# The last step's second layer puts tokens on the partitions, on top of transposed sums

### What does this kernel compute?

```python
h = gelu(x @ ew1[e] + eb1[e])                 # 256 -> 1024
out += w_be[:, e] * mask[e] * (h @ ew2[e] + eb2[e])   # 1024 -> 256, for two picked experts
x = x + out + (gelu(x @ sw1 + sb1) @ sw2 + sb2)       # shared expert
# second block: rows and columns change places by reshape
E = x.reshape(b, 256, 1024)
w = weight * y[:, None, :] / sqrt(256)
w = w * rsqrt(sum(w * w) + 1e-8)
x = x + einsum('boi,bil->bol', w, E).reshape(b, 1024, 256)
```

### What does the change do?

In the last step (T_LAST = 11) the second layer has h as the stationary operand, so that the tokens come out on the partitions. The banks it adds to are first filled with the transposed `acc` of the last group, by products with the identity (`turn_last`, at chunk 1 of the step). The coefficients are multiplied into h while it is split (`scale_high` on ScalarE, `scale_low` on VectorE). The last `add_step` is gone, and parts 3 and 4 are replaced by `mix_last` and the loops beside it. The hidden banks are a ring of two instead of four in this step. Some hooks lie one chunk or more later: the logits from (2, 0) to (2, 1), `turn` of parts 0 and 1 from chunk 4 to chunk 5, their `conv` from chunk 7 to chunk 0 of the next step. The last store is issued by ScalarE. In the diff, the declarations of the new semaphores are left out.

```diff
--- before.py
+++ after.py
@@ -47,7 +47,12 @@
 T_LAST = len(STEPS) - 1
 
 
-PARTS = [(0, 0, RH, 6), (0, RH, RH, 7), (1, 0, RH, 10), (1, RH, 1, T_LAST), (1, RH + 1, 1, T_LAST)]
+
+PARTS = [(0, 0, RH, 6), (0, RH, RH, 7), (1, 0, RH, 10)]
+
+
+LAST = [(r, oc) for r in range(RH) for oc in range(DC)]
+LAST_BY_SP, LAST_BY_ACT = LAST[:-1], LAST[-1]
 
 H_RING, HID_RING, G_RING = 4, 4, 3
 WARM_UPS = 10
@@ -197,6 +202,12 @@
         rows_copied = sem("rows_copied")
...
@@ -211,19 +222,33 @@
         LAST_STEP_OF_BUFFER = {2: 4, 3: 6, 4: 8}
 
         def t_bank(k, ic):
-            return {0: mlp[1], 1: mlp[0], 2: mlp[0], 3: mlp[0], 4: hid[2:]}[k][ic]
+            return {0: mlp[1], 1: mlp[0], 2: mlp[0]}[k][ic]
 
         def t_all(k, ic):
             return t_bank(k, ic)[:, 0:PARTS[k][2] * D]
 
-        def conv_bank(k, oc):
-            return {3: hid[oc], 4: mlp[1][oc]}[k] if k > 2 else t_bank(k, oc)
+
+        def last_rows(r, ic):
+            return (mlp[1] if r == 0 else hid[2:])[ic][:, 0:D]
+
+        def last_conv(r, oc):
+            return (hid if r == 0 else mlp[0])[oc][:, 0:D]
+
+
+        def hid_bank(n):
+            return hid[n % (HID_RING if n < HC * T_LAST else 2)]
+
+        def last_cols(r):
+            return slice(r * D, (r + 1) * D)
 
         def in_rows(r, rs):
             return slice(r % RH * D, (r % RH + rs) * D)
 
         def cols(tile, g, c, r, rs, i0, i1):
             return tile[:, g, c].rearrange("p (r i) -> p r i", r=RH)[:, r:r + rs, i0:i1]
+
+        def of_block(tile, i0, i1):
+            return tile.rearrange("p (r i) -> p r i", r=RH)[:, :, i0:i1]
 
         def of_small(name, pattern=None, parts=P, **sizes):
             at = sm[0:parts, SMALL_AT[name]]
@@ -270,7 +295,11 @@
                     sp.wait_ge(y_ready, DC * k + oc + 1)
                     sp.dma_start(out[b, oc, :, r * D:(r + rs) * D],
                                  acc[:, 2 * b + r // RH, oc, in_rows(r, rs)]).then_inc(stored, 16)
-            sp.wait_ge(stored, 16 * DC * len(PARTS))
+            for m, (r, oc) in enumerate(LAST_BY_SP):
+                sp.wait_ge(y_ready, DC * len(PARTS) + m + 1)
+                sp.dma_start(out[B - 1, oc, :, (RH + r) * D:(RH + r + 1) * D],
+                             acc[:, GROUPS - 1, oc, last_cols(r)]).then_inc(stored, 16)
+            sp.wait_ge(stored, 16 * DC * (len(PARTS) + RH))
 
         @block.gpsimd
         def _(pool):
@@ -428,6 +457,15 @@
                     last = nc.scalar.activation(w2_hi[:, u, q], w2_raw[:, q], ACT.Copy)
                 last.then_inc(w_hi_ready, 1)
 
+            def scale_high(n):
+                act.wait_ge(gelu_ready, n + 1)
+                act.wait_ge(h_used, n - H_RING + 1)
+                for s, _, _, i0, i1 in pieces(1):
+                    k = (SLOTS - 1) * SEG + s
+                    last = nc.scalar.activation(of_block(h_hi[:, n % H_RING], i0, i1), of_block(gelu[:, n % G_RING], i0, i1),
+                                                ACT.Copy, scale=coef[:, B - 1, k:k + 1])
+                last.then_inc(h_scaled, 1)
+
             high_x(0)
             high_w1(1)
             high_w1(2)
@@ -435,7 +473,7 @@
             after = {(0, 0): [(high_w1, 3), (high_w2, 0)], (0, 1): [(high_w1, 4)], (0, 2): [(high_w2, 1)],
                      (0, 3): [(high_w2, 2)], (0, 4): [(high_x, 1)], (0, 5): [(high_w2, 3)],
                      (1, 0): [(high_x, 2)], (1, 3): [(high_x, 3)],
-                     (8, 4): [(copy_rows, 0)], (9, 4): [(copy_rows, 1)], (11, 5): [(copy_rows, 2)]}
+                     (8, 5): [(copy_rows, 0)], (9, 5): [(copy_rows, 1)], (11, 5): [(copy_rows, 2)]}
 
             for t, (u, h) in enumerate(STEPS):
                 load, b = UNITS[u]
@@ -449,8 +487,10 @@
                     if j == 0 and load:
                         act.wait_ge(b1_landed, 16 * load)
                     by = b1[:, load, j:j + 1] if load else of_small("sb1")[:, j:j + 1]
-                    nc.scalar.activation(gelu[:, n % G_RING], hid[n % HID_RING][:], ACT.Gelu_apprx_tanh,
+                    nc.scalar.activation(gelu[:, n % G_RING], hid_bank(n)[:], ACT.Gelu_apprx_tanh,
                                          bias=by).then_inc(gelu_ready, 1)
+                    if t == T_LAST:
+                        scale_high(n)
                     for load_n, chunk in HIGH_FROM.items():
                         if chunk <= n < chunk + HC:
                             high_weights(load_n, n - chunk)
@@ -459,8 +499,19 @@
                             add_biases(batch, n - block_from)
                     for what, arg in after.get((t, j), []):
                         what(arg)
-            copy_rows(3)
-            copy_rows(4)
+            for r in range(RH):
+                act.wait_ge(last_rows_ready[r], 1)
+                for c in range(IC):
+                    nc.scalar.activation(rows_hi[:, c, last_cols(r)], last_rows(r, c), ACT.Copy).then_inc(last_hi_ready, 1)
+                if r == 0:
+                    act.wait_ge(y_ready, DC * len(PARTS))
+                for c in range(IC):
+                    act.wait_ge(last_lo_ready, IC * r + c + 1)
+                    nc.scalar.activation(rows[:, c, last_cols(r)], last_rows(r, c), ACT.Copy).then_inc(last_rows_copied, 1)
+            act.wait_ge(y_ready, DC * (len(PARTS) + RH))
+            r, oc = LAST_BY_ACT
+            act.dma_start(out[B - 1, oc, :, (RH + r) * D:(RH + r + 1) * D],
+                          acc[:, GROUPS - 1, oc, last_cols(r)]).then_inc(stored, 16)
 
         @block.vector
         def _(dve):
@@ -545,7 +596,7 @@
                 dve.wait_ge(rows_copied, IC * (k + 1))
                 for c in range(DC):
                     dve.wait_ge(conv_ready, DC * k + c + 1)
-                    v.scalar_tensor_tensor(out=acc[:, 2 * b + r // RH, c, at], in0=conv_bank(k, c)[:, 0:rs * D],
+                    v.scalar_tensor_tensor(out=acc[:, 2 * b + r // RH, c, at], in0=t_bank(k, c)[:, 0:rs * D],
                                            scalar=norm[:, b * DC + c:b * DC + c + 1], in1=rows[:, c, at],
                                            op0=ALU.mult, op1=ALU.add).then_inc(y_ready, 1)
 
@@ -598,6 +649,16 @@
                 else:
                     v.tensor_tensor(w2_lo[:, u, q], w2_raw[:, q], w2_hi[:, u, q], ALU.subtract).then_inc(w2_ready, 1)
 
+
+            def scale_low(n):
+                dve.wait_ge(h_scaled, n - HC * T_LAST + 1)
+                for s, _, _, i0, i1 in pieces(1):
+                    k = (SLOTS - 1) * SEG + s
+                    last = v.scalar_tensor_tensor(out=of_block(h_lo[:, n % H_RING], i0, i1),
+                                                  in0=of_block(gelu[:, n % G_RING], i0, i1), scalar=coef[:, B - 1, k:k + 1],
+                                                  in1=of_block(h_hi[:, n % H_RING], i0, i1), op0=ALU.mult, op1=ALU.subtract)
+                last.then_inc(h_ready, 1)
+
             v.memset(run_sum[:], 0.0).then_inc(dve_step, 1)
             chain[0] += 1
             a, z = W1_CHUNKS[0]
@@ -612,22 +673,25 @@
                      (0, 4): [(low_w2, 2)], (0, 5): [(low_x, 1)], (0, 7): [(low_w2, 3)],
                      (1, 0): [(sum_tokens, 0)], (1, 1): [(sum_tokens, 1)], (1, 4): [(silu_of_cond, 0), (low_x, 2)],
                      (1, 5): [(sum_tokens, 2)], (1, 6): [(low_x, 3)], (1, 7): [(sum_tokens, 3)],
-                     (2, 0): [(copy_logits, 0)], (2, 4): [(pick_top, 0)], (3, 0): [(copy_coef, 0)],
+                     (2, 1): [(copy_logits, 0)], (2, 4): [(pick_top, 0)], (3, 0): [(copy_coef, 0)],
                      (4, 4): [(scale_mod, 0)], (4, 5): [(high_mod, 0)], (4, 6): [(low_mod, 0)],
                      (4, 7): [(low_mod, 1)], (5, 5): [(sum_norm, 0)],
-                     (8, 4): [(low_rows, 0)], (8, 7): [(add_rows, 0)], (9, 4): [(low_rows, 1)], (9, 7): [(add_rows, 1)],
+                     (8, 5): [(low_rows, 0)], (9, 0): [(add_rows, 0)], (9, 5): [(low_rows, 1)], (10, 0): [(add_rows, 1)],
                      (11, 5): [(low_rows, 2)], (11, 7): [(add_rows, 2)]}
 
             for t in range(len(STEPS)):
                 for j in range(HC):
                     n = HC * t + j
-                    if n >= H_RING:
-                        dve.wait_ge(h_used, n - H_RING + 1)
-                    dve.wait_ge(gelu_ready, n + 1)
-                    v.tensor_copy(h_hi[:, n % H_RING], gelu[:, n % G_RING]).then_inc(h_hi_ready, 1)
-                    dve.wait_ge(h_hi_ready, n + 1)
-                    v.tensor_tensor(h_lo[:, n % H_RING], gelu[:, n % G_RING], h_hi[:, n % H_RING],
-                                    ALU.subtract).then_inc(h_ready, 1)
+                    if t == T_LAST:
+                        scale_low(n)
+                    else:
+                        if n >= H_RING:
+                            dve.wait_ge(h_used, n - H_RING + 1)
+                        dve.wait_ge(gelu_ready, n + 1)
+                        v.tensor_copy(h_hi[:, n % H_RING], gelu[:, n % G_RING]).then_inc(h_hi_ready, 1)
```

(104 more changed lines are left out.)

### What did one profiled run look like?

One profiled execution on the slowest core, in us unless ns is written; L12 is line 12 of the kernel. 1 busy time (PEld: TensorE's weight loads), 2 busy tenths in 40 slices (PEclk: granted clock), 3 DMA queues, 4 the chain that ended last, 5 costly groups with the idle time before them and its releaser, 6 DMA issues.

```text
span 291.6 us, 3590 instructions
## 1 busy us (share of the span) xinstructions
PE 283.7 (97%) x1282; PEld 233.9 (80%) x1282; DVE 182.3 (63%) x373; ACT 110.8 (38%) x198; POOL 22.7 (8%) x64
## 2 busy tenths in 40 slices
PE   7999998999999999999999999999999999999985
PEld 6888886887888888888888888878878888888864
DVE  2976787352995688665685664686565445356544
ACT  4743421223474644345344223463125122223303
POOL 3400000539200000001000000000000000000000
PEclk9999999999999999999999999999999999999999
DMA  6920000007043003400012400000100100000012
GB/s 211 395 82 2 0 1 2 0 2 287 4 144 138 8 1 144 144 2 0 0 39 108 144 0 0 3 0 0 72 0 2 72 0 2 0 0 1 2 72 72
DMA packets 5201, 15.74 MB, mean 54 GB/s; under 512 B 1216, under 2 KB 1728, under 8 KB 4160
## 3 DMA queue, kind: packets, MB, share of 16 engines
q1 hardware_dynamic: 5040, 15.26, 14.4%
q10 hardware_dynamic: 144, 0.26, 0.3%
HBM read 13.42 MB, written 2.10 MB: 53 GB/s over the span
## 4 chain that ended last, share of the span: by engine, by line
PE 91%; DVE 4%; DMA 2%; ACT 1%; issue 1%; DVEq 0%
PE mlp L652 16%; PE mlp L653 15%; PE mlp L654 15%; PE hid L746 14%; PE hid L740 14%; PE hid L743 14%; DMA acc<-in_xt_dram 2%; DVE acc L573 1%; PE mlp L690 1%; ACT gelu L452 1%; DVE h_hi L627 1%; DVE run_sum L482 0%; DVE x_lo L590 0%; DVE h_lo L629 0%; PE hid L652 0%
## 5 line engine op out<-in xcount | busy, mean ns | idle before, releaser
L627 DVE CAST h_hi<-gelu 128x512 fp32r<-128x512 f32 x96 | 41.0, 427 | 90.9 <-ACT gelu L452 90.4
L452 ACT ACTIVATE gelu<-hid,b 128x512 f32<-128x512 f32 x64 | 44.1, 690 | 111.2 <-PE hid L746 111.2
L652 PE MATMUL mlp<-h_hi,w_hi 128*128 128x512 f32 x192 | 75.2, 392 | 0.0
L740 PE MATMUL hid<-x_hi,w_hi 128*128 128x512 f32 x192 | 74.9, 390 | 0.2 <-ACT x_hi L381 0.2
L743 PE MATMUL hid<-x_hi,w_lo 128*128 128x512 f32 x192 | 74.8, 390 | 0.1
L746 PE MATMUL hid<-x_lo,w_hi 128*128 128x512 f32 x192 | 74.9, 390 | 0.0
L654 PE MATMUL mlp<-h_hi,w_lo 128*128 128x512 f32 x192 | 74.8, 389 | 0.0
L653 PE MATMUL mlp<-h_lo,w_hi 128*128 128x512 f32 x192 | 74.7, 389 | 0.0
L629 DVE TENSOR_TENSOR h_lo<-gelu,h_hi 128x512 fp32r<-128x512 f32 x96 | 67.1, 699 | 3.3
L740 PEld LDWEIGHTS hid<-x_hi,w_hi 128*128 128x128 f32 x192 | 36.0, 188 | 8.0 <-ACT x_hi L381 0.3
L743 PEld LDWEIGHTS hid<-x_hi,w_lo 128*128 128x128 f32 x192 | 36.0, 188 | 7.9 <-POOL w_lo L303 0.4
(11 more groups left out here) (116 smaller groups left out, 136.0 us busy)
## 6 DMA issues: line engine op xcount, KB each, us to landing
w_raw<-in_w1e_dram SPq DMA_DIRECT2D x4, 1024.0 KB, 4.9
w_raw<-in_w2e_dram SPq DMA_DIRECT2D x4, 1024.0 KB, 4.8
acc<-in_xt_dram SPq DMA_DIRECT2D x4, 512.0 KB, 9.5
out_dram<-acc SPq DMA_DIRECT2D x6, 256.0 KB, 2.1
w_raw<-in_w1s_dram SPq DMA_DIRECT2D x3, 256.0 KB, 6.5
w_raw<-in_w2s_dram SPq DMA_DIRECT2D x1, 768.0 KB, 8.3
out_dram<-acc SPq DMA_DIRECT2D x4, 128.0 KB, 1.9
w_raw<-in_w1s_dram ACTq DMA_DIRECT2D x1, 256.0 KB, 4.8
```

The lines of the kernel that those rows point to most:

```text
L452: nc.scalar.activation(gelu[:, n % G_RING], hid[n % HID_RING][:], ACT.Gelu_apprx_tanh, bias=by).then_inc(gelu_ready, 1)
L627: v.tensor_copy(h_hi[:, n % H_RING], gelu[:, n % G_RING]).then_inc(h_hi_ready, 1)
L652: nc.tensor.matmul(to, s_hi, m_hi, start=first, stop=False)
L740: nc.tensor.matmul(to, w1_hi[:, w, j, c], x_hi[:, grp, c], start=(c == 0), stop=False)
```

### How fast was the old version?

| What | Value |
|---|---|
| median of 3 runs | 293.29 us |
| profiled execution: its own time, its span | 293.4 us, 291.6 us |
| TensorE matmul busy | 283.7 us (97%), 1282 instructions |
| TensorE weight load busy | 233.9 us (80%) |
| VectorE busy | 182.3 us (63%) |
| ScalarE busy | 110.8 us (38%) |
| GpSimd busy | 22.7 us (8%) |
| granted TensorE clock | 1.0 of full speed |
| gelu of one chunk (L452), mean | 690 ns |
| in the tail: three additions (L573), two transposes up to the next wait | 1.01 us, 0.34 us |
| in the tail: one rows_hi (L398), one rows_lo (L538), 128x256 | 0.39 us, 0.43 us |

### What was expected?

TensorE was taken to bound the kernel, busy for 97% of the span at full granted clock. The terms -2.4 - 1.6 + 1.75 + 0.3 = -1.95 gave 291.3 us, range 290.0 to 292.6.

### Faster or slower?

The kernel now needs 0.86% less time.

The changed kernel takes 290.67 us (290.60 to 290.75, 4 runs) against 293.20 us before on the same chip: a ratio of 0.9914, 95% interval 0.9896 to 0.9931, so about 2.5 us less (2.0 to 3.0 by the interval). The granted clock is 1.0 until TensorE's last product.

A forecast was written before the change was run, and what follows sets the result against it.

The forecast's parts named there:

- moving the hooks saves 1.6 us: TensorE's waits before the logits (0.8 us) and for additions ahead of transposes (0.8 us) vanish one step later: 1.6 us saved.
- the tail gets 2.4 us shorter: Behind the second layer's last product, up to the end of the last addition: 5.9 us before, 3.5 after, 2.4 saved.
- the eight products with the identity cost 1.75 us: Full-precision products added to TensorE's stream: sixteen passes at the pace of eight transposes in 0.87 us, 1.75 us more.
- the strongest way to slower: Sixteen passes at the warm-up's 0.22 take 3.6 us and ScalarE delivers the last h 2 us late: 295.1 us; slower 0.07.
- 96 products of 256 columns cost 0.3 us more than 48 of 512: In TensorE's stream, 96 products at 0.118 us replace 48 at 0.23 us, adding 0.3 us.
- the ring of two hidden banks holds: In the last step ScalarE needs 2.0 us a chunk (gelu 0.69, three scalings of 0.43) against TensorE's 2.7: two banks should hold.

### Why was the prediction right?

**The main cause of the gain is the later hooks, and not the new last step.** With the hooks alone moved in the kernel before, the time fell from 293.24 to 291.09 us, by 2.15 (interval 1.7 to 2.7); with only the last step changed it fell to 292.89, by 0.35 (0.03 to 0.6). Together they make 2.50 of the measured 2.53. A hook is a small task put between two chunks' products in TensorE's program. Where its data is not there, the products behind it wait too: at the second transposes before, they wait until 218.14 for VectorE's additions, and the next product of the second layer, whose h was split three chunks earlier, starts only at 218.96. One chunk later, 2.7 us, the data is there: with the hooks moved alone, TensorE waits nowhere between the start and the tail.

**Forecast: moving the hooks saves 1.6 us, the idle time of TensorE that the waits name. Right in kind, 0.5 too small.** The starts of gelu, which follow each chunk's last product, show 0.87 for the logits and 0.47 and 0.77 for the two sets of transposes, 2.1 in all, where the recorded idle times were 0.79, 0.23 and 0.57. A matmul of 512 columns is recorded with 0.39 us, but in a stream the next one starts 0.227 behind it. Idle time counted from the recorded end thus misses 0.16 us at each wait, 0.5 at three. The timeline of the kernel before shows it at the second transposes:

```profile
217.19 0.39 PE L746 MATMUL hid<-x_lo,w_hi 128*128 128x512 f32 x1
218.14 1.06 PE L690 MATMUL mlp<-ident,acc 128*128 128x128 f32 x8 [0.57 <-DVE acc L573]
```

From start to start it is 0.95 us, 0.72 more than the usual distance, where the brackets count 0.57. The Trainium skill, "TensorE: Matmul & The Clock Gate", section "Single matmul latency", gives the latency of a single bf16 matmul at full clock as a constant of about 166 ns plus its columns over 2.4 GHz. For 512 columns that makes 0.379 us, an estimate; the recorded duration here, of fp32r products at a granted clock of 1.0, is 0.39, near it.

**Forecast: the tail gets 2.4 us shorter. It got 2.82 shorter: right in kind, with both ends of the tail before misread.** The tail before was put at 5.9 us, from 282.97 to 288.85. The addition at 288.38, taken for the last, is the first of two in a row, and they end at 289.26, 0.4 later. And 282.97 is read on the scale of the chain, which places products 0.17 us behind their recorded starts, while the other terms are distances between starts: the next record starts at 282.80. So that tail was 6.46 us, and that of the changed kernel is 3.64, where 3.5 was forecast. Nearly all of the gain is the stretch from the end of the second layer to the first product of the second block, 2.67 us before (282.80 to 285.47) and none now; the 24 products that follow give another 0.12. The reason given was that the sums lie transposed already and that one row's split runs behind the other row's products. Both parts are there, in unequal sizes: when the two rows' sums were completed together instead, by the order of the last four chunks alone, the kernel took 0.74 us more (291.41 us) and the tail 0.6 more, so about 2.2 of the 2.82 do not hang on the order of the rows. In the tail before, the addition and the transposes with their handovers take 1.7 (282.80 to the first split at 284.49) and the split of the rows 1.0.

**Forecast: the eight products with the identity cost 1.75 us, as sixteen passes at the pace of the transposes. Right.** The gelu starts show 1.81, and without these products the kernel took 288.86 us, 1.81 less than the changed kernel. The warm-up's pace of 0.22 us for a pass, the strongest way to slower, did not come: the sixteen records went at 0.113 each. Why the warm-up's twenty, in the first 6 us of the program, took 0.22 each at a granted clock that reads 1.0 no run shows. The Trainium skill, "FP8 and Floating Point Precision", section "TensorE Precision Notes", says that a true FP32 product takes four passes through the array. By that rule each of the eight products streams 4 x 128 columns, as many as one fp32r product of 512, which takes 0.227 us here; 8 x 0.227 = 1.82, an estimate that agrees with the measured 1.81. The trace records two matmuls for each product and not four, so the time fits the rule and the count of passes itself is not seen.

**Forecast: 96 products of 256 columns cost 0.3 us more than 48 of 512. They cost 0.64, so the term was half its size.** They start every 0.120 us and not every 0.118, and those of 512 every 0.227 and not every 0.23: 96 x 0.120 - 48 x 0.227 = 0.62. A third digit that was rounded, times 96 and times 48, is the whole error; the traces show 0.64 from the gelu of chunk (11, 2) to the end of the second layer.

**Forecast: the ring of two hidden banks holds, since ScalarE needs 2.0 us for a chunk against TensorE's 2.7. Right.** TensorE shows no wait in the last step of the changed kernel. The scalings took 0.43 us each, and the last low part of h was ready at 277.39, while its first product came at 279.28. So even with the copies of the rows on ScalarE 1.9 us were left at the last chunk.

In sum, -2.82 - 2.11 + 1.81 + 0.64 = -2.48, against -2.53 measured. The prediction had -1.95: every term has the right sign, but the hooks are 0.5 too small, the tail 0.4 and the products of 256 columns 0.3. The last two errors point opposite ways and nearly cancel. That is luck, and it is why the terms forecast for the last step, 2.4 - 1.75 - 0.3 = 0.35, match so well the 0.35 us that the last step gave when it was changed alone.

### What carries over to other kernels?

Where TensorE is the bound, first list the hooks at which it waits, and move each by one chunk where later tasks leave room: that cost nothing here and gave 2.15 us, where the new last step gave 0.35. Work that hides a tail is paid for in the full stream of the bounding engine: here 2.82 us of tail were bought with 2.45 us of products, so count both before building it. For a wait in a stream of matmuls, take the distance from start to start, less the usual distance, and not the idle time behind the recorded end. And take the end of a stretch of matmuls in the same way in both kernels: the last product's recorded end and the start of the next one lie 0.16 us apart here.

### What did the runs show of the hardware?

- A product of 256 fp32r columns behind a weight load of its own started every 0.120 us, one of 512 every 0.227, while the weight loads are recorded with 0.19 us each: they overlap, and for 256 columns the recorded weight load is longer than the distance between the products. The two distances differ by 0.107 for 256 columns, which leaves 0.013 us that each product costs beside its columns.
- A full-precision product of 128 x 128 with the identity costs 0.226 us of TensorE (eight cost 1.81), a transpose of the same tile 0.109 (eight in 0.87).
